# Three buffers in turns for the rows that a recurrence sends to the experts

## What was changed

From group 8 on the rows take three buffers in turns, (g - 8) % 3; groups 0 to 7 keep two. The third set of rows, `ysc3`, is a tile of its own beside `ysc`, `slot_u` has three parts, and a third semaphore `moe_sent2` counts its sends. Each wait names the buffer of its group and the number of sends that earlier groups made from it; the loads of the expert stage wait for the three semaphores in place of two, for the same groups as before.

```diff
-        slot_u = sb("slot_u", [2, 2, BPB], U32)
+        slot_u = sb("slot_u", [3, 2, BPB], U32)
...
+        ysc3 = sb("ysc3", [BPB, ROW])
...
+        def row_buffer(g):
+
+            return g % 2 if g < B else (g - B) % 3
+
+        def rows_sent(g):
+
+            return 16 * 2 * BPB * sum(row_buffer(k) == row_buffer(g) for k in range(g))
+
+        def rows_all_sent(p, groups):
+
+            return 16 * 2 * BPB * sum(row_buffer(k) == p for k in range(groups))
+
+        def sent_rows(g):
+
+            return ysc3[:, :, :] if row_buffer(g) == 2 else ysc[:, row_buffer(g)]
...
-                def sent(p, groups):
-                    sp.wait_ge(sm(f"sent{p}"), 16 * 2 * BPB * groups)
+                def sent(groups):
+                    for p in range(3):
+                        if rows_all_sent(p, groups):
+                            sp.wait_ge(sm(f"sent{p}"), rows_all_sent(p, groups))
...
-                for p in range(2):
-                    sent(p, (m + 1) * B // 2 - 1)
+                sent((m + 1) * B - 2)
...
-                        xs[:, :], bass.IndirectOffsetOnAxis(slot_u[:, g % 2, k, n:n + 1], 0),
-                        ysc[:, g % 2, n, :], None).then_inc(s(f"moe_sent{g % 2}"), 16)
+                        xs[:, :], bass.IndirectOffsetOnAxis(slot_u[:, row_buffer(g), k, n:n + 1], 0),
+                        sent_rows(g)[:, n, :], None).then_inc(s(f"moe_sent{row_buffer(g)}"), 16)
...
                         ch.wait(k_ohw)
-                        ve.wait_ge(s(f"moe_sent{g % 2}"), 16 * 2 * BPB * (g // 2))
-                        ch.mark(ve.tensor_tensor(ysc[:, g % 2, :, D:D + E], ohw[:, 0], ohw[:, 1], ALU.add))
-                        ch.mark(ve.scalar_tensor_tensor(ysc[:, g % 2, :, TO:TO + E], oh[:, 1], float(B * L),
+                        if rows_sent(g):
+                            ve.wait_ge(s(f"moe_sent{row_buffer(g)}"), rows_sent(g))
+                        ch.mark(ve.tensor_tensor(sent_rows(g)[:, :, D:D + E], ohw[:, 0], ohw[:, 1], ALU.add))
+                        ch.mark(ve.scalar_tensor_tensor(sent_rows(g)[:, :, TO:TO + E], oh[:, 1], float(B * L),
...
-                        ve.tensor_copy(slot_u[:, g % 2], slot[:, :, :]).then_inc(s("moe_slot"), 1)
+                        ve.tensor_copy(slot_u[:, row_buffer(g)], slot[:, :, :]).then_inc(s("moe_slot"), 1)
...
             def route_rows(g):
                 act.wait_ge(s("moe_rstd"), g + 1)
-                if g >= 2:
-                    act.wait_ge(s(f"moe_sent{g % 2}"), 16 * 2 * BPB * (g // 2))
-                normalise(g % B * BPB, lambda j: ysc[:, g % 2, j, 0:D], r_rstd, r_shift, "moe_y")
+                if rows_sent(g):
+                    act.wait_ge(s(f"moe_sent{row_buffer(g)}"), rows_sent(g))
+                normalise(g % B * BPB, lambda j: sent_rows(g)[:, j, 0:D], r_rstd, r_shift, "moe_y")
...
-                        ins = pe.transpose(ps[:, route_banks(g)[half], j * P:(j + 1) * P], ysc[:, g % 2, n, 0:D], ident[:, :])
+                        ins = pe.transpose(ps[:, route_banks(g)[half], j * P:(j + 1) * P], sent_rows(g)[:, n, 0:D], ident[:, :])
```

More of the change, by code:

```diff
@@ L546, in moe_sync @@
                         sp.wait_ge(sm("filled"), 16 * E * (m + 1))
-                        for p in range(2):
-                            sent(p, (m + 1) * B // 2)
+                        sent((m + 1) * B)
                         if m == 0:
```

## The computation

```python
x = L0_attn_a_hidden_states                                  # (8, 1024, 128)
x = x + _L0_attn_a_ref(_layernorm(x), ...)                   # chunked delta rule
x = x + _L0_ffn_ref(_layernorm(x), router_w, w_fc, b_fc, w_proj, b_proj)
x = x + _L0_attn_b_ref(_layernorm(x), ...)                   # the recurrence
x = x + _L0_ffn_ref(_layernorm(x), router_w, w_fc, b_fc, w_proj, b_proj)

def _L0_attn_b_ref(inputs, W_rkv, b_rkv, W_o, b_o, nu_log, gamma_log):
    r, k, v = split(inputs @ W_rkv + b_rkv)
    r, k = sigmoid(r), exp(k)
    u1, u2 = scan(lam, k * v), scan(lam, k)                  # y[t] = lam * y[t-1] + u[t]
    return ((u1 + gamma * k * v) / (u2 + gamma * k + 1e-06) * r) @ W_o + b_o

def _L0_ffn_ref(x, router_w, w_fc, b_fc, w_proj, b_proj):
    topk_probs, topk_idx = top_k(softmax(x @ router_w.T), 2) # weights made to sum to 1
    h = gelu_new(x @ w_fc[e] + b_fc[e])                      # for the experts e of the token
    return sum_e(combine[e] * (h @ w_proj[e] + b_proj[e]))
```

## Where the time went without the edit

| what | value |
|---|---|
| time, median of 3 runs | 1360.24 us |
| the profiled execution, time | 1356.83 us |
| its span | 1355.1 us |
| DVE (VectorE) busy | 1073.1 us (79%) |
| PE (TensorE) busy | 1007.6 us (74%) |
| POOL (GpSimd) busy | 769.5 us (57%) |
| ACT (ScalarE) busy | 722.3 us (53%) |
| L655 POOL, `xs<-ysc,slot_u`, 256 sends | 271.1 us busy, 1059 ns each |
| share of the chain that ended last: PE, DVE, POOL | 35%, 26%, 13% |

### Profiler output for the unedited kernel

The page is one execution under the profiler, slowest core; times in us unless marked ns, Lnnn a source line. Parts: engine busy times, 40 slices in busy tenths (PEclk is TensorE's granted clock), DMA queues, the critical chain, the costliest instruction groups (busy, mean ns, idle before and its releaser), DMA issues.

```text
span 1355.1 us, 33123 instructions
## 1 busy us (share of the span) xinstructions
PE 1007.6 (74%) x11963; PEld 738.8 (55%) x11963; DVE 1073.1 (79%) x3235; ACT 722.3 (53%) x1555; POOL 769.5 (57%) x656
## 2 busy tenths in 40 slices
PE   4656768677786555799999973676675599999950
PEld 2224555545555444678888861244343488788840
DVE  2386898989989885589788864899998589787845
ACT  2344353543534221477777853676665567777730
POOL 3331256656664616467777662137777757777650
PEclk9677768596867557699999996676675799999985
DMA  5100111111111201459788833012111669788839
GB/s 133 55 24 26 41 34 61 37 50 41 63 39 53 64 3 50 175 200 297 257 284 287 287 128 124 31 62 87 43 45 48 224 231 287 257 290 284 281 106 350
DMA packets 78625, 184.34 MB, mean 136 GB/s; under 512 B 16735, under 2 KB 44826, under 8 KB 68224
## 3 DMA queue, kind: packets, MB, share of 16 engines
q1 hardware_dynamic: 51280, 142.04, 31.5%
q0 software_dynamic: 17280, 35.70, 7.5%
q10 hardware_dynamic: 9904, 4.49, 1.2%
HBM read 131.20 MB, written 52.79 MB: 136 GB/s over the span
## 4 chain that ended last, share of the span: by engine, by line
PE 35%; DVE 26%; POOL 13%; issue 12%; ACT 7%; DMA 6%; SPq 1%; POOLq 0%; DVEq 0%; ACTq 0%
PE ps L1771 6%; POOL xs L655 6%; POOL res L705 4%; PE ps L1991 3%; PE ps L1992 3%; PE ps L1993 3%; DMA res<-orow,idt 2%; PE ps L2005 2%; PE ps L2003 2%; PE ps L2004 2%; ACT ysc L1425 2%; POOL rstd L627 2%; DVE prod L832 2%; PE ps L1918 2%; PE ps L1809 2%
## 5 line engine op out<-in xcount | busy, mean ns | idle before, releaser
L705 POOL DMA_INDIRECT res<-orow,idt x284 | 294.4, 1036 | 123.3 <-issue 81.1
L655 POOL DMA_INDIRECT xs<-ysc,slot_u x256 | 271.1, 1059 | 126.0 <-issue 73.9
L1152 DVE TENSOR_TENSOR hidl<-hidf,hidh 128x512 fp32r<-128x512 f32 (+1 forms) x320 | 198.2, 636 | 15.1 <-ACT hidh L1617 9.5
L1615 ACT ACTIVATE hidf<-ps,wb 128x512 f32<-128x512 f32 (+1 forms) x320 | 198.7, 655 | 5.8 <-PE ps L1993 5.1
L1991 PE MATMUL ps<-yTh,wb 128*128 128x512 f32 (+1 forms) x320 | 126.5, 395 | 0.0
L627 POOL TENSOR_TENSOR rstd<-rstd,neg_half 128x8 f32<-128x8 f32 x16 | 38.9, 2430 | 152.1 <-DVE rstd L761 93.5
L2003 PE MATMUL ps<-hidh,wb 128*128 128x512 f32 (+1 forms) x320 | 124.6, 389 | 0.0
L1993 PE MATMUL ps<-yTh,wb 128*128 128x512 f32 (+1 forms) x320 | 119.4, 373 | 0.0
L1992 PE MATMUL ps<-yTl,wb 128*128 128x512 f32 (+1 forms) x320 | 119.4, 373 | 0.0
L2005 PE MATMUL ps<-hidh,wb 128*128 128x512 f32 (+1 forms) x320 | 117.9, 368 | 0.0
L2004 PE MATMUL ps<-hidl,wb 128*128 128x512 f32 (+1 forms) x320 | 117.5, 367 | 0.0
(11 more groups left out here) (299 smaller groups left out, 2517.9 us busy)
## 6 DMA issues: line engine op xcount, KB each, us to landing
wb<-wblob SPq DMA_DIRECT2D x80, 1032.0 KB, 5.5
xt<-xs SPq DMA_DIRECT2D x62, 288.0 KB
wblob<-hl SPq DMA_DIRECT2D x16, 512.0 KB
fin<-res SPq DMA_DIRECT2D x14, 512.0 KB, 10.4
hidf<-res SPq DMA_DIRECT2D x10, 512.0 KB, 4.1
res<-orow,idt POOLq DMA_INDIRECT x284
xs<-ysc,slot_u POOLq DMA_INDIRECT x256
rs<-res SPq DMA_DIRECT2D x8, 512.0 KB, 4.6
```

What stands on the lines that cost most here:

```text
L655: pool.indirect_dma_start(xs[:, :], bass.IndirectOffsetOnAxis(slot_u[:, g % 2, k, n:n + 1], 0), ysc[:, g % 2, n, :], None).then_inc(s(f"mo ...
L705: pool.indirect_dma_start(res[m][:, :], bass.IndirectOffsetOnAxis(idt[:, t % IR, j:j + 1], 0), orow[:, t % OR, j, :], None, bounds_check=2 ...
L1152: ve.tensor_tensor(hidl[:, t % 2, c, 0:n], hidf[:, t % 2, c, 0:n], hidh[:, t % 2, c, 0:n].bitcast(F32), ALU.subtract)\
L1615: ins = act.activation(hidf[:, t % 2, c, 0:n], ps[:, c, 0:n], ACT.Gelu_apprx_tanh, bias=b_col)
```

## Forecast, written ahead of the run

It took ScalarE's wait for sends to hold the recurrence at 27.5 us a batch, with VectorE's 26.2 or 26.3 the next bound. Savings of 3.6 and 2.0 us made 1360.24 - 5.6 = 1354.6 us; range 1349.0 to 1360.5, 8 in 10.

## On the chip

Run time stayed within half a per cent, down by 0.46%.

The changed kernel took 1353.24 us (median of 6 runs, 1348.79 to 1357.08) against 1359.51 us for the kernel before (6 runs, 1357.32 to 1362.89): a ratio of 0.9954, with a 95% interval of 0.9937 to 0.9971. It is faster by about 6.3 us. The profiled execution took 1352.96 us, its span 1351.2 us.

A forecast was written before the change was run, and what follows sets the result against it.

The forecast's parts named there:

- Two microseconds of waiting on ScalarE are worth 1.2 us a turn: Recurrence loop: without ScalarE's 2 us wait for sends, a batch falls from 27.5 us to VectorE's 26.2 or 26.3.
- Three turns give 3.6 us: Recurrence loop: three batches save 1.2 us each, 3.6 us in all.
- The last stretch: Last batch of the recurrence, where VectorE stood 2.4 us: saves about 2.0 us, the length of ScalarE's wait.
- The second expert stage starts 5.6 us sooner: Second expert stage: its first loads wait for group 13's sends, so it starts 5.6 us sooner, itself unchanged.
- The other side: GpSimd's sends: a second takes 2.48 us, not 0.96, in each of four batches; 6.0 us come back, 1360.6 us.

## Review

### Why the prediction was right, and where its terms were off

The main cause of the 6.3 us is one wait of ScalarE. In the recurrence ScalarE wrote the normalised rows of a group only when the rows of the group two before had been sent from the same buffer; it stood 2.0 us there in each of four turns, and TensorE, VectorE and GpSimd stood behind it. With that one wait put back into the changed kernel, and all else of the change kept, the time was 1359.4 us, 1.0006 of the kernel before; without it the changed kernel took 1353.24 us, 0.9954.

- *Two microseconds of waiting on ScalarE are worth 1.2 us a turn, because VectorE, busy 26.2 of 27.5 us, becomes the bound.* Right. A turn is the time from one wide scan of VectorE to the next. The turns went from 27.46, 27.49 and 27.66 us to 26.22, 26.15 and 26.22, and the chain that ended last now runs on VectorE from scan to scan. Where two of VectorE's wide instructions were left out, 2.3 us a turn, two buffers still took 27.45 and 27.46 us in the second and third of these turns (28.99 in the first), so VectorE was not the bound before.
- *Three turns give 3.6 us.* Right in kind, a little small: they gave 4.02 us (1.24 + 1.34 + 1.44). The term was 27.5 less 26.3 us for each; the turns had been up to 27.66 and fell to as little as 26.15.
- *The last stretch, from the last of these scans to the second expert stage, gives 2.0 us, the length of ScalarE's wait.* 2.36 us, and set by another engine than was said, so that the size came near is luck. VectorE did not find the logits of the last of these groups ready; it still stood 1.84 us for them. GpSimd's sends were what bound the stretch after: from its power at 996.98 us to its last send for group 13 at 1055.48 us the chain is GpSimd alone. That way is 58.50 us, where it was 61.12 before (997.66 to 1058.78): the idle of 2.05 us before the slots of group 13 became the 0.30 us that lies between any two sends, and two slow sends became shorter (2.73 and 1.83 us, then 2.44 and 1.18).
- *The second expert stage starts 5.6 us sooner, and nothing in it changes: 1354.6 us.* Between the scan ahead of the first turn that waited and that start 6.38 us were saved, and from there to the end of the span it was 289.3 us in place of 290.2, so the stage gave nothing back; the medians differ by 6.27 us (1359.51 and 1353.24). The time forecast was 1.4 us above the one measured: 0.8 us is the two terms above, and the rest comes from its start at 1360.24 us, where six runs of the kernel before gave 1359.51. The range, 1349.0 to 1360.5 us, took in no gain at all, so it is the turns that bear the mechanism out, and not the time.
- *The other side: the closer packing makes a second send a turn slow, and the time is 1360.6 us.* It did not come: one send a turn took 2.49 us, as before (2.48). VectorE's scans and GpSimd's sends moved together: the power starts 0.17 us into VectorE's first scan, as before (0.18). A second slow send can come, but not at that price: with three buffers and VectorE's work cut by 2.2 us a turn, GpSimd fell behind, the power fell out of the scan and took 1.68 us in place of 3.59, the sends that fell into it instead took 2.15 to 2.96 us, and GpSimd's turn was 26.05 us, hardly more than the 25.9 us that it needs in the changed kernel (26.2 less its wait of 0.28).

That the wait is a matter of when sends land, and not of the number of buffers, was shown with two buffers in the kernel before: a constant in place of GpSimd's reciprocal root, 1.5 us shorter ahead of the sends, brought the turns to 26.14 to 26.19 us and the time to 0.9954 of the kernel before (0.9932 to 0.9975), as the third buffer did.

### What to carry to other kernels

A buffer that is written again too soon can close a loop through several engines; the chain that ended last shows it as a round of engines that returns to its start once a turn, with a DMA's landing in it. The gain of one more buffer in a turn is then not the wait at the buffer (2.0 us here) but the distance to the next bound, the work of the busiest engine in that stage (26.2 of 27.5 us), and that is read from a window of one turn. Once it is reached, easing that engine alone gives little when another is close: here GpSimd waits only 0.28 us a turn for VectorE, and taking 2.2 us of work a turn from VectorE brought 0.1 us. A stretch at the end of the loop can have another bound and is read by itself: here it was GpSimd's sends.

### What the runs showed of the hardware

GpSimd is held up while VectorE runs a wide instruction with two inputs from SBUF; here the longest are the scans (128x1032). VectorE's timeline of the kernel after:

```profile
912.12 1.22 DVE L1217 TENSOR_TENSOR hidf<-hidf 128x1024 f32<-128x1024 f32 x1
...
944.43 2.30 DVE L1285 TENSOR_TENSOR_SCAN seq<-seq 128x1032 f32<-128x1032 f32 x1
...
953.32 2.30 DVE L1330 TENSOR_TENSOR_SCAN seq<-seq 128x1032 f32<-128x1032 f32 x1
```

GpSimd's timeline beside the first of them:

```profile
910.91 0.96 POOL L672 DMA_INDIRECT xs<-ysc,slot_u  x1 [0.30 <-issue]
912.18 2.00 POOL L672 DMA_INDIRECT xs<-ysc,slot_u  x1 [0.30 <-issue]
```

The power that began at 944.60 us, in the first scan, took 3.59 us; the same power took 1.67 us where no scan ran beside it. The send that began at 953.90 us, in the second scan, took 2.49 us in place of 0.96 and ended 0.77 us after the scan (956.39 against 955.62); the slow send at 945.34 us of the kernel with three buffers and less work for VectorE ended 0.76 us after its scan (944.77 + 2.30 = 947.07). And in the kernel with the root left out, the constant that was to cost 0.2 us cost 2.12: it ended at 940.60 us, together with the scan beside it (938.30 + 2.31 = 940.61).

It is not the scan alone. The send at 912.18 us began in a TENSOR_TENSOR and ended 0.84 us after it (914.18 against 913.34). In the kernel after, all 17 sends up to 1045 us that began with more than 0.2 us of such a wide instruction still to run ended 0.76 to 0.93 us after its end, and took between 1.06 and 2.49 us; all others took 0.95 to 1.06 us. So the length of a GpSimd instruction here can be mostly waiting, and how much depends on what VectorE does when it begins.

By the Trainium skill's page "SBUF — State Buffer", section "Who interferes with whom", a VectorE instruction with two SBUF inputs contends with a GpSimd instruction that reads SBUF, over an interface that the two share. The trace agrees, by the pairs above.
